# Row-by-row fetches on SyncE and ScalarE for six lookups of the last field of three tiles

**Profiler page.** The page is one execution under the profiler, slowest core; times in us unless marked ns, Lnnn a source line. Parts: engine busy times, 40 slices in busy tenths (PEclk is TensorE's granted clock), DMA queues, the critical chain, the costliest instruction groups (busy, mean ns, idle before and its releaser), DMA issues.

```text
span 1086.6 us, 9575 instructions
## 1 busy us (share of the span) xinstructions
PE 570.8 (53%) x3845; PEld 321.5 (30%) x3845; DVE 128.5 (12%) x153; ACT 137.0 (13%) x420; POOL 785.3 (72%) x836
## 2 busy tenths in 40 slices
PE   0003003004999922103699960300399998998887
PEld 0001001002546501001354630100154564456565
DVE  0101001001012110010020220100101030110111
ACT  0000000000212300000121220000021232232311
POOL 6777777777777777777777777777777777777720
PEclk9998556556999965555799995655699999998889
DMA  9933113112362531312334641311236266869893
GB/s 360 392 125 104 27 26 103 27 27 65 84 200 63 194 104 45 85 27 56 92 113 115 197 136 27 104 27 26 65 85 190 45 222 215 284 241 340 297 384 122
DMA packets 63585, 147.80 MB, mean 136 GB/s; under 512 B 17447, under 2 KB 17590, under 8 KB 63542
## 3 DMA queue, kind: packets, MB, share of 16 engines
q1 hardware_dynamic: 34300, 102.84, 26.5%
q0 software_dynamic: 26624, 27.32, 12.4%
q10 hardware_dynamic: 2618, 17.04, 4.0%
HBM read 147.13 MB, written 0.00 MB: 135 GB/s over the span
## 4 chain that ended last, share of the span: by engine, by line
POOL 68%; issue 22%; PE 7%; DMA 2%; ACT 0%; DVE 0%; POOLq 0%; ACTq 0%
POOL rows L411 68%; PE acc L647 6%; DMA rows<-table,idx_all 2%; PE turned L588 1%; PE acc L607 0%; DVE bags L427 0%; DMA idx_all<-idx 0%; ACT by_batch L480 0%; ACT hidden L488 0%; POOLq L288 0%; PE lin_ps L693 0%; PE turned L596 0%; PE turned L574 0%; ACT feat L472 0%; ACT y L551 0%
## 5 line engine op out<-in xcount | busy, mean ns | idle before, releaser
L411 POOL DMA_INDIRECT rows<-table,idx_all x832 | 785.1, 944 | 256.4 <-issue 252.0
L647 PE MATMUL acc<-slot,feat 128*32 128x128 f32 (+4 forms) x1404 | 250.3, 400 | 18.2 <-ACT feat L472 11.2
L576 PE MATMUL turned<-consts,bags 128*128 128x128 f32 x39 | 10.5, 406 | 473.2 <-DVE bags L427 473.2
L647 PE MATMUL acc<-w_sb,hidden 128*128 128x416 f32 (+3 forms) x1280 | 240.7, 440 | 8.4 <-ACT hidden L493 5.2
L427 DVE TENSOR_REDUCE bags<-rows 128x128 f32<-128x1024 f32 (+2 forms) x78 | 96.3, 1252 | 590.3 <-DMA rows<-table,idx_all 590.2
L647 PEld LDWEIGHTS acc<-slot,feat 128*32 128x32 f32 (+2 forms) x1404 | 130.9, 152 | 112.8 <-issue 81.4
L647 PEld LDWEIGHTS acc<-w_sb,hidden 128*32 128x32 f32 (+2 forms) x1280 | 118.7, 147 | 102.4 <-issue 79.0
L576 PEld LDWEIGHTS turned<-consts,bags 128*128 128x128 f32 x39 | 6.4, 199 | 481.1 <-DVE bags L427 393.7
L435 DVE TENSOR_TENSOR feat<-turned,feat 128x384 f32<-128x384 f32 (+4 forms) x72 | 31.8, 445 | 357.1 <-PE turned L588 324.2
L472 ACT ACTIVATE feat<-turned 128x512 f32<-128x512 f32 (+4 forms) x23 | 9.1, 397 | 496.8 <-PE turned L576 470.4
L480 ACT ACTIVATE by_batch<-acc 128x416 f32<-128x416 f32 (+4 forms) x88 | 39.5, 449 | 181.6 <-PE acc L647 181.6
(11 more groups left out here) (22 smaller groups left out, 65.2 us busy)
## 6 DMA issues: line engine op xcount, KB each, us to landing
slot<-w SPq DMA_DIRECT2D x138, 512.0 KB
slot<-w SPq DMA_DIRECT2D x58, 256.0 KB
w_sb<-w ACTq DMA_DIRECT2D x2, 6656.0 KB, 39.4
rows<-table,idx_all POOLq DMA_INDIRECT x832, 2.5
rows<-w SPq DMA_DIRECT2D x14, 512.0 KB, 10.0
w_sb<-w ACTq DMA_DIRECT2D x1, 3328.0 KB, 61.0
w_sb<-w SPq DMA_DIRECT2D x13, 256.0 KB, 6.8
by_batch<-w SPq DMA_DIRECT2D x4, 512.0 KB
```

The costliest lines, as they stand in the source:

```text
L411: nc.gpsimd.indirect_dma_start(rows[:, (chunk.begin + g) * DIM:(chunk.begin + g + 1) * DIM], None, table_d, bass.IndirectOffsetOnAxis(ap=i ...
L576: last = nc.tensor.transpose(out, bag, ident)
L647: last = nc.tensor.matmul(sum_of(tile, p, s)[j * m:(j + 1) * m, 0:blocks[s].width], source[:, k], weights[:, column:column + blocks[s].width],
```

**Old kernel.**

| | before |
|---|---|
| time, median of 3 runs | 1089.84 us (1089.51 to 1091.91) |
| profiled execution | 1088.64 us, its span 1086.6 us |
| GpSimd busy | 785.3 us (72%) |
| TensorE busy, matmuls | 570.8 us (53%) |
| ScalarE busy | 137.0 us (13%) |
| VectorE busy | 128.5 us (12%) |
| chain that ended last | GpSimd 68%, issue 22%, TensorE 7%, DMA 2% |

**Task.**

```python
V, D, F, L, B = 125000, 64, 26, 8, 512
IN_DIM = F * D                 # 1664
HIDDENS = (1024, 1024, 512)
pooled = emb_table[x].sum(axis=2)          # x: 512 x 26 x 8
feat = pooled.reshape(x.shape[0], -1)
for w1, b1, w2, b2 in layers:
    h = jax.nn.relu(feat @ w1 + b1)
    feat = jax.nn.relu(h @ w2 + b2 + feat)
return jax.nn.sigmoid(feat @ lin_w + lin_b)
```

**Patch.** In each of the three 128-row tiles, lookups 2 to 7 of the last field (the second half of chunk 12) can be fetched without GpSimd. For each of the 128 samples a queue loads six indices from SBUF into registers and issues six DMAs of one table row each. SyncE does rows 0 to 79 of a tile, ScalarE rows 80 to 127, in portions put between their other work: `sync_places` names tile, layer and slab before which a portion stands, `scalar_places` tile and bag unit. `DIRECT` has the count of six; GpSimd still fetches the other ten lookups of the chunk, of which two of the last field go into the same buffer. That buffer (`beside`, two halves) is the eighth slab slot, so that slabs rotate through 7 slots until the second layer of tile 2. VectorE sums the chunk in two operations.

```diff
--- before.py
+++ after.py
@@ -51,7 +51,14 @@
 
 
 
+DIRECT = [6, 6, 6, 0, 0, 0]
+DIRECT_TILES = [t for t, count in enumerate(DIRECT) if count]
+BY_SYNC = 80
+
+
+
 SLOTS = 8
+BESIDE = SLOTS - 1
 HEAD = 2
 
 
@@ -178,6 +185,9 @@
         self.t, self.k, self.begin, self.index = t, k, begin, index
         self.columns = ALL[t].columns
         self.after = 0
+
+        self.pooled = self.columns - (DIRECT[t] if k == FC - 1 else 0)
+        self.in_ring = self.columns // FPC if k == FC - 1 and DIRECT[t] else self.columns
 
 
 def lay_out_chunks():
@@ -208,7 +218,7 @@
 
 def landed(at):
 
-    return sum(16 * CHUNKS[i].columns for i in range(at % LANDINGS, at + 1, LANDINGS))
+    return sum(16 * CHUNKS[i].pooled for i in range(at % LANDINGS, at + 1, LANDINGS))
 
 
 def lay_out_slabs():
@@ -236,8 +246,10 @@
 def lay_out_homes():
 
 
-    free, homes = list(range(SLOTS)), []
+    free, homes = list(range(BESIDE)), []
     for i, (t, n, k) in enumerate(USES):
+        if i == USE[DIRECT_TILES[-1], 1, ALL[DIRECT_TILES[-1]].f_order()[0][0]]:
+            free = free + [BESIDE]
         if i == USE[LAST - 2, 1, ALL[LAST - 2].f_order()[0][0]]:
             free = EARLY_AREAS + free
         if i == USE[LAST - 1, 0, 0]:
@@ -263,6 +275,33 @@
 def used_before(i):
 
     return max([at + 1 for at in range(i) if HOMES[at] == HOMES[i]], default=0)
+
+
+def sync_places(t):
+
+    return ([((0, 0, 7), 27), ((0, 0, 11), 27), ((0, 1, 2), 26)] if t == 0 else
+            [((t - 1, 1, 7), 6), ((t - 1, 2, 7), 6), ((t, 0, 7), 9), ((t, 0, 11), 16), ((t, 1, 2), 28), ((t, 1, 4), 15)])
+
+
+def scalar_places(t):
+
+    return [((0, 0), 26), ((0, 1), 22)] if t == 0 else [((t, 1), 14), ((t, 2), 28), ((t, 3), 6)]
+
+
+def lay_out_fetches(places, first, end):
+
+    fetches = {}
+    for t in DIRECT_TILES:
+        at = first
+        for place, count in places(t):
+            fetches.setdefault(place, []).append((t, at, at + count))
+            at += count
+        assert at == end
+    return fetches
+
+
+SYNC_FETCHES = lay_out_fetches(sync_places, 0, BY_SYNC)
+SCALAR_FETCHES = lay_out_fetches(scalar_places, BY_SYNC, P)
 
 
 IDENT, HALVES, QUARTERS = 0, P, P + P // 2
@@ -305,6 +344,7 @@
         y = sb("y", [1, P])
         slots = [sb(f"slot{i}", [P, max(HIDDENS)]) for i in range(SLOTS)]
         w2 = [sb(f"w2_{n}_sb", [P, HC[n], IN_DIM]) for n in range(3)]
+        beside = [slots[BESIDE][:, i * LOOKUPS * DIM:(i + 1) * LOOKUPS * DIM] for i in range(2)]
         ident = consts[:, IDENT:IDENT + P]
         sums = {2: consts[:, HALVES:HALVES + P // 2], 4: consts[:, QUARTERS:QUARTERS + P // 4]}
 
@@ -350,6 +390,8 @@
         slab_in = {slot: sem(f"slab_in{slot}") for slot in sorted(set(HOMES))}
         slabs_used = sem("slabs_used")
         rows_in = [sem(f"rows_in{i}") for i in range(LANDINGS)]
+        by_sync_in = {t: sem(f"by_sync_in{t}") for t in DIRECT_TILES}
+        by_scalar_in = {t: sem(f"by_scalar_in{t}") for t in DIRECT_TILES}
         rows_added = sem("rows_added")
         bags_turned = sem("bags_turned")
         bags_copied = sem("bags_copied")
@@ -374,11 +416,33 @@
             sp.dma_start(biases[:, :], biases_d).then_inc(small_in, 16)
             sp.dma_start(lin_b[:, :], lin_b_d).then_inc(small_in, 16)
 
+            registers = [sp.alloc_register(f"sync_row{i}") for i in range(max(DIRECT))]
+
+            def fetch_rows(t, first, end):
+                chunk = CHUNKS[t * FC + FC - 1]
+                if first == 0 and t > 1:
+
+                    sp.wait_ge(rows_added, (t - 1) * FC)
+                for p in range(first, end):
+                    at = chunk.index + chunk.in_ring
+                    sp.load(registers[:DIRECT[t]], idx_all[p:p + 1, at:at + DIRECT[t]])
+                    for i in range(DIRECT[t]):
+                        place = i * DIM
+                        row = sp.snap(registers[i], min_val=0, max_val=table_d.shape[0] - 1)
+                        sp.dma_start(beside[t % 2][p:p + 1, place:place + DIM],
+                                     table_d[bass.ds(row, 1), :]).then_inc(by_sync_in[t], 16)
+
+            sp.wait_ge(idx_in, 16)
             for i, (t, n, k) in enumerate(USES):
                 slot, before = HOMES[i], used_before(i)
+                for fetch in SYNC_FETCHES.get((t, n, i - USE[t, n, ALL[t].order_of(2 * n)[0][0]]), []):
+                    fetch_rows(*fetch)
                 if before:
 
                     sp.wait_ge(slabs_used, before)
+                if slot == BESIDE and not before:
+
+                    sp.wait_ge(rows_added, (DIRECT_TILES[-1] + 1) * FC)
                 if slot in EARLY_AREAS and not before:
 
                     sp.wait_ge(rows_added, (LAST - 1) * FC)
@@ -407,9 +471,15 @@
                 if chunk.after:
 
                     pool.wait_ge(rows_added, chunk.after)
-                for g in range(chunk.columns):
+
+                skipped = chunk.columns - chunk.pooled
+                for g in [*range(chunk.in_ring), *range(chunk.in_ring + skipped, chunk.columns)]:
+                    if g < chunk.in_ring:
+                        place = rows[:, (chunk.begin + g) * DIM:(chunk.begin + g + 1) * DIM]
+                    else:
+                        place = beside[chunk.t % 2][:, (g - chunk.in_ring) * DIM:(g - chunk.in_ring + 1) * DIM]
                     nc.gpsimd.indirect_dma_start(
-                        rows[:, (chunk.begin + g) * DIM:(chunk.begin + g + 1) * DIM], None, table_d,
+                        place, None, table_d,
                         bass.IndirectOffsetOnAxis(ap=idx_all[:, chunk.index + g:chunk.index + g + 1], axis=0),
                     ).then_inc(rows_in[at % LANDINGS], 16)
 
@@ -423,11 +493,21 @@
                 if t and k == 0:
 
                     dve.wait_ge(bags_turned, bag_units_before(t))
-                gathered = rows[:, chunk.begin * DIM:(chunk.begin + chunk.columns) * DIM]
-                nc.vector.tensor_reduce(
-                    bags[:, k, :].rearrange("p (f d) -> p f d", f=FPC),
-                    gathered.rearrange("p (f l d) -> p f d l", f=FPC, d=DIM),
-                    AX.X, ALU.add).then_inc(rows_added, 1)
+                gathered = rows[:, chunk.begin * DIM:(chunk.begin + chunk.in_ring) * DIM]
+                if k == FC - 1 and DIRECT[t]:
+                    nc.vector.tensor_reduce(bags[:, k, 0:DIM], gathered.rearrange("p (l d) -> p d l", d=DIM), AX.X, ALU.add)
+
+                    dve.wait_ge(by_sync_in[t], 16 * DIRECT[t] * BY_SYNC)
+                    if BY_SYNC < P:
+                        dve.wait_ge(by_scalar_in[t], 16 * DIRECT[t] * (P - BY_SYNC))
+                    nc.vector.tensor_reduce(
+                        bags[:, k, DIM:P], beside[t % 2][:, 0:ALL[t].lookups * DIM].rearrange("p (l d) -> p d l", d=DIM),
+                        AX.X, ALU.add).then_inc(rows_added, 1)
+                else:
+                    nc.vector.tensor_reduce(
+                        bags[:, k, :].rearrange("p (f d) -> p f d", f=FPC),
+                        gathered.rearrange("p (f l d) -> p f d l", f=FPC, d=DIM),
+                        AX.X, ALU.add).then_inc(rows_added, 1)
 
             def add_features(u, features, turned_ap, residual):
 
@@ -518,10 +598,29 @@
                                                 bias=params[:, B2[n] + k:B2[n] + k + 1])
                 last.then_inc(residual_ready, 1)
 
+            registers = [act.alloc_register(f"scalar_row{i}") for i in range(max(DIRECT))]
+
+            def fetch_rows(t, first, end):
+                chunk = CHUNKS[t * FC + FC - 1]
+                if first == BY_SYNC and t > 1:
+
+                    act.wait_ge(rows_added, (t - 1) * FC)
+                for p in range(first, end):
+                    at = chunk.index + chunk.in_ring
+                    act.load(registers[:DIRECT[t]], idx_all[p:p + 1, at:at + DIRECT[t]])
+                    for i in range(DIRECT[t]):
+                        place = i * DIM
+                        row = act.snap(registers[i], min_val=0, max_val=table_d.shape[0] - 1)
+                        act.dma_start(beside[t % 2][p:p + 1, place:place + DIM],
+                                      table_d[bass.ds(row, 1), :]).then_inc(by_scalar_in[t], 16)
+
             act.wait_ge(small_in, 64)
+            act.wait_ge(idx_in, 16)
             for tile in ALL:
                 t, m = tile.t, tile.m
                 for u in range(tile.early_units if tile.last else int(tile.late), len(tile.bag_units)):
+                    for fetch in SCALAR_FETCHES.get((t, u), []):
+                        fetch_rows(*fetch)
                     copy_bags(tile, u)
                 for p in range(2 * LAYERS):
                     n, blocks = p // 2, tile.blocks_of(p)
```

**Estimate beforehand.** GpSimd's indirect DMAs were taken to bound the kernel; 1090 us, plus 9 for SyncE's late last rows, minus 2 for early gathering, gave 1097 us, range 1070 to 1140 us, with 0.56 for slower by over 0.2%.

**Effect.** The edit cost 21.9% of the run time.

The kernel became slower: 1328.99 us (median of 4 runs, 1326.86 to 1329.73) against 1089.84 us. The ratio is 1.2186, with a 95% interval of 1.2165 to 1.2207. The profiled execution's span is 1327.5 us, against 1086.6.

A forecast was written before the change was run, and what follows sets the result against it.

The forecast's parts named there:

- what GpSimd saves: GpSimd, before tile 2's last chunk is reduced: 18 fewer lookups at 1.247 us save 22.4 us; alone about 1067 us.
- the lost slot: Slab buffer: losing one of eight slab slots falls where TensorE idles and costs nothing.
- what the end follows: Kernel end: follows the reduction of tile 2's last chunk, at 783.82 us before the change, by a nearly fixed 303 us.
- the early gathering: GpSimd in the later tiles: gathering them early gives back perhaps 2 us.
- the cost of a row on SyncE: SyncE's queue: six issues, 1.7 us, plus register load and arithmetic put at two more such issues; 2.2 us a row.
- the last 15 rows: SyncE, tile 2: wait until slab 9 is used, 757.3 us, then take 33 us; landed at 793, 9 us later than 783.82.
- a case in which a row of 2.8 us delays the second tile: SyncE: 2.8 us a row delays tile 1, carries into tile 2's fetches, ends above 1130 us; no separate chance given.

**Why the prediction was wrong.**

It forecast 1097 us, slower by 0.7%, within 1070 to 1140; the kernel took 1328.99 us. The direction came out, the size didn't.

- **Right: what GpSimd saves.** 18 lookups fewer at 1.247 us each were put at 22.4 us, or 1067 us. With every row fetch left out, and the seven slots and the two-part sum kept, the kernel took 1065.72 us, 23.7 us under the 1089.46 us of the kernel before on that chip. That the lost slot costs nothing was right too.
- **Right in the main: what the end follows.** It was said to follow the last sum of the third 128-row tile by a nearly fixed 303 us. That sum went from 783.82 to 1034.01 us, 250.2 us later, and the span grew by 240.9 us. But before the change the chain that ended last ran through GpSimd for 68% of the span and TensorE for 7%, and GpSimd's last gather began at 1041 us, so the 303 us were still paced by gathers. With 160 gathers left at that sum instead of 207 the rest took 293.5 us: the early gathering gave back 9.3 us rather than the 2 us forecast.
- **Wrong: the cost of a row on SyncE.** It was put at 2.2 us, six issues at the 0.28 us seen at the kernel's start plus two more such issues for the load and the arithmetic. A row takes 3.55 us: the register load alone is 1.0 us, during which the queue does nothing else, and a DMA whose address comes from a register follows the last one after 0.42 us. With one register load per portion of rows instead of one per row, a row took 2.53 us and the kernel 1120.69 us.
- **Wrong: only the last 15 rows were added up.** The sum took all earlier rows to be done, and let the last 15 start at 757.3 us, when TensorE has used a certain weight slab. At 3.54 us a row, the 68 rows that SyncE has for a tile after the compute stage of the tile ahead take 240.6 us, and with 8.3 us of other issues between them 249 us. The compute stage, in which SyncE follows TensorE slab by slab and fits in only 12 rows, takes 96 us. That makes 346 us for a tile that GpSimd gathers in about 252 us (202 lookups at 1.247 us). It is the main cause of the result: **SyncE's queue has more rows to issue than the time of a tile holds**, and the delay adds up from tile to tile, with the last sums at 341.8, 687.8 and 1034.0 us. Putting the last 15 rows ahead of the slab load that the prediction had them wait for changed nothing (1327.97 us).
- **The two errors together.** The right cost on the last 15 rows alone would have ended them at 757.3 + 53.3 + 2.5 = 813 us and given about 1117 us, still inside the range; this is an estimate. The right count of rows at 2.2 us each would have given 96 + 150 + 8 + 1 = 255 us a tile, hardly more than GpSimd's 252, also an estimate. So the 1.3 us missing in a row, 91 us a tile over 68 rows, is what turned a loss of a few us into one of 239.
- **Where the predicted wait was real.** With three lookups instead of six, a row took 2.25 us, and in the second tile the last 15 rows did wait for the slab, which TensorE had used at 509.8 us. That run took 1100.51 us, close to the forecast 1097, but partly by luck: it saves only half of GpSimd's 18 lookups, its last sum came at 804.8 us where 793 was forecast, and the rest took 293.5 us instead of 303.
- **Said, but mis-sized:** the prediction had a case in which a row of 2.8 us delays the second tile and carries over, ending above 1130 us. That is what happened, with a row of 3.55 us. It should have been the likeliest case, with the load of the register as the first suspect, since nothing read from the profile before bounded it.
- **Not named: ScalarE.** The prediction counted its row copies but added no time for them. It fetches 48 rows a tile at about 3.7 us, between the copies that TensorE waits for. With its rows alone, SyncE's left out, the kernel took 1138.69 us, 49 us over the kernel before, so this half alone undoes the gain as well. With SyncE's rows alone the kernel took 1303.71 us; beside SyncE, ScalarE's rows add 25 us, nearly all in the first tile, whose last sum came at 313.8 instead of 341.8 us.

**What to carry to other kernels.**

Before work is moved from a busy engine to idle queues, multiply the whole of it by its cost in the queue and set it against the time of one period, not only the piece that stands last: here 80 rows a tile at 3.55 us are 284 us of one queue, and all 128 rows save 7.5 us of GpSimd. A queue that idles may be waiting in order for another engine: SyncE waited 950.1 us for TensorE to use its slabs before the change and still 318.5 us after it, in which it could issue nothing else. A gather by registers pays for a load and an issue per row: six lookups of 128 rows are 128 x 3.55 = 454 us of queue time (an estimate, with SyncE's cost for all rows), where six indirect DMAs of GpSimd take 7.5 us.

**What the runs showed of the hardware.**

- A load of six registers from SBUF holds SyncE's queue for 0.99 us (median of 240), ScalarE's for 1.05 us, and a load of three is nearly as long (0.95 us). It doesn't overlap with the issues around it.
- DMAs of one 256-byte row with an address from a register follow one another after 0.42 us on SyncE. After a DMA of a single number with a fixed address, at the start of the kernel before, the next began after 0.28 us. The Trainium skill, "DMA: Bandwidth & Descriptors", section "Issuing engines are not separate DMA queues", says that issuing from several engines saves only the time to initiate a DMA, usually small against the DMA itself. For rows of 256 bytes that initiation time was nearly the whole cost: the last copy was issued by 1033.05 us, and the sum began 1.0 us after it.
- Each of GpSimd's indirect DMAs took as long beside the 2304 small ones on the other queues as without them: 946 ns against 944.
